# First expert layer in f16 halves with unit scales, third layer in three float32r passes, ReLU in place in PSUM, other orders

**Profiler page.** How to read it: one execution, slowest core, us unless ns; L and a number is a source line. 1 busy time by engine, 2 the same in 40 slices (tenths; PEclk the granted TensorE clock), 3 DMA queues, 4 the chain that set the end, 5 groups by cost and what they waited for, 6 DMA issues and landing times. The chain is left out here.

```text
span 130.8 us, 1886 instructions; the slowest of 8 cores (128.0 to 130.8 us)
## 1 busy us (share of the span) xinstructions
PE 122.6 (94%) x531; PEld 81.2 (62%) x533; DVE 102.2 (78%) x324; ACT 74.8 (57%) x167; POOL 31.3 (24%) x41
## 2 busy tenths in 40 slices
PE   5899987989999999999999999999899999999990
PEld 2373774848577756665788666866475766667540
DVE  1379489898899999899899967999996698453922
ACT  3104029956568778827793565574792778626530
POOL 3840807234235030007503030030700000300030
PEclk9999999999999999999999999999999999999998
DMA  4899960000000000000000020000002000020002
GB/s 116 181 281 326 334 223 1 5 0 0 0 0 3 0 3 0 5 0 0 0 0 5 0 80 0 0 3 0 0 3 80 5 0 0 0 80 0 0 0 80
DMA packets 2601, 5.93 MB, mean 45 GB/s; under 512 B 288, under 2 KB 544, under 8 KB 2592
## 3 DMA queue, kind: packets, MB, share of 16 engines
q1 hardware_dynamic: 2592, 5.82, 14.4%
HBM read 4.77 MB, written 1.05 MB: 44 GB/s over the span
## 5 line engine op out<-in xcount | busy, mean ns | idle before, releaser
L495 PE MATMUL Y<-h,eo 128*128 128x512 f32 x64 | 31.6, 600 | 0.6 <-DVE h L815 0.5
L602 ACT ACTIVATE h_relu<-Z,t_col,s_col 128x512 f32<-128x512 f32 x32 | 24.1, 774 | 6.4 <-PE Z L487 6.2
L806 DVE SCALAR_TENSOR_TENSOR h_lo<-Z,h_hi 128x512 fp32r<-128x512 f32 x32 | 21.9, 686 | 6.4 <-ACT h_hi L594 6.1
L594 ACT ACTIVATE h_hi<-Z 128x512 fp32r<-128x512 f32 x32 | 19.1, 596 | 13.0 <-PE Z L474 12.3
L815 DVE TENSOR_TENSOR h<-h_relu,route 128x512 f32<-128x512 f32 x32 | 23.2, 744 | 3.4 <-PE Y L495 2.1
L470 PE MATMUL Z<-x_hi,e_hi 128*128 128x512 f32 x32 | 16.1, 502 | 0.2 <-DVE h_lo L806 0.2
L484 PE MATMUL Z<-h_hi,e_hi 128*128 128x512 f32 x32 | 16.0, 500 | 0.0
L495 PEld LDWEIGHTS Y<-h,eo 128*128 128x128 f32 x64 | 11.2, 189 | 7.1 <-issue 3.9
L370 PE MATMUL Y<-steady 128*128 128x512 bf16 x35 | 12.7, 515 | 1.6 <-DVE steady L623 1.5
L872 POOL TENSOR_TENSOR residual<-residual,y_bias 128x512 f32<-128x512 f32 x4 | 5.6, 1404 | 30.7 <-ACT residual L576 30.7
L487 PE MATMUL Z<-h_lo,e_hi 128*128 128x512 f32 x32 | 12.8, 400 | 0.2 <-DVE h_lo L806 0.2
(11 more groups left out here) (146 smaller groups left out, 211.2 us busy)
## 6 DMA issues: line engine op xcount, KB each, us to landing
tok_in<-in_tok_dram SPq DMA_DIRECT2D x3, 384.0 KB, 11.2
xt<-in_xt_dram SPq DMA_DIRECT2D x4, 256.0 KB, 9.2
out_dram<-out_sb SPq DMA_DIRECT2D x4, 256.0 KB, 2.0
e1t<-in_e1t_dram SPq DMA_DIRECT2D x1, 512.0 KB, 10.1
e<-in_e_dram SPq DMA_DIRECT2D x1, 512.0 KB, 10.7
eo<-in_eo_dram SPq DMA_DIRECT2D x1, 512.0 KB, 11.7
packed<-in_pack_dram SPq DMA_DIRECT2D x1, 393.0 KB, 7.1
tok_in<-in_tok_dram SPq DMA_DIRECT2D x1, 256.0 KB, 5.3
```

The lines of the kernel that those rows point to most:

```text
L495: pe.matmul(Y[:, :], eo[:, e, :], h2[d][:, :], start=(e == 0), stop=(e == NE - 1)).then_inc(s.y_done, 1)
L594: act.activation(h1_hi[d][:, :], Z1[:, i % 2, :], ACT.Relu).then_inc(s.h1_ready, 1)
L602: act.activation(h2_relu[i % RELU_DEPTH][:, :], Z2[:, i % 2, :], ACT.Relu, bias=t_col[:, 1, e:e + 1], scale=s_col[:, 1, e:e + 1]).then_inc ...
L806: dve.scalar_tensor_tensor(h1_lo[d][:, :], Z1[:, i % 2, :], 0.0, h1_hi[d][:, :].bitcast(F32), ALU.max, ALU.subtract).then_inc(s.h1_lo_read ...
```

**Old kernel.**

- time, median of 3 (lowest to highest): 132.82 us (132.81 to 132.96)
- the profiled execution, its own time: 132.95 us
- span of its slowest core (all cores): 130.8 us (128.0 to 130.8)
- PE matmul busy: 122.6 us, 94%
- VectorE (DVE) busy: 102.2 us, 78%
- ScalarE (ACT) busy: 74.8 us, 57%
- GpSimd (POOL) busy: 31.3 us, 24%
- granted TensorE clock, by core: 0.983 to 1.000

**Task.**

```python
x = x + gnn(layernorm(x), adj, ...)          # attention in blocks of 64, MLP of three layers, layer norm
x = x + ffn(layernorm(x), ...)

def ffn(x, ...):                             # 8 experts, all applied to every token
    feat = jnp.mean(x, axis=0)
    w = jax.nn.softmax(feat @ Wr + br, axis=-1)
    h = jnp.einsum('bfd,edh->bfeh', x, W1) + b1
    h = jax.nn.relu(_bn(h, g1, be1, m1, v1))
    h = jnp.einsum('bfeh,ehk->bfek', h, W2) + b2
    h = jax.nn.relu(_bn(h, g2, be2, m2, v2))
    y = jnp.einsum('bfeh,ehd->bfed', h, Wo) + bo
    return jnp.einsum('bfed,fe->bfd', y, w)
```

**Change tried.** The weights of L1 are scaled by 1 over a unit, one number per hidden feature (from the absolute sums of its weights and its norm), and L1's weights and activations are split in f16 halves; the second layer's weights are multiplied by the unit on GpSimd. L3 now splits its weights and activations in float32r halves and makes three passes: ScalarE makes the high halves, GpSimd the low halves. The second ReLU is written back into its PSUM bank, and VectorE's product with the router weight reads it there; the next L2 into that bank now waits for this product instead of the ReLU. All four orders are new.

```diff
-RELU_DEPTH = 4
+Q_DEPTH = 3
+RANGE_1 = 2.0 ** -10
...
-        e1_hi = sb("e1_hi", [P, NE, P], F32R)
-        e1_lo = sb("e1_lo", [P, NE, P], F32R)
+        e1_hi = sb("e1_hi", [P, NE, P], F16)
+        e1_lo = sb("e1_lo", [P, NE, P], F16)
...
+        eo_hi = sb("eo_hi", [P, NE, P], F32R)
+        eo_lo = sb("eo_lo", [P, NE, P], F32R)
...
-        x_hi = sbs(2, "x_hi", [P, N], F32R)
-        x_lo = sbs(2, "x_lo", [P, N], F32R)
+        x_hi = sbs(2, "x_hi", [P, N], F16)
+        x_lo = sbs(2, "x_lo", [P, N], F16)
...
-        h2_relu = sbs(RELU_DEPTH, "h2_relu", [P, N])
-        h2 = sbs(DEPTH, "h2", [P, N])
+        h2 = sbs(Q_DEPTH, "h2", [P, N])
+        h2_hi = sbs(DEPTH, "h2_hi", [P, N], F32R)
+        h2_lo = sbs(DEPTH, "h2_lo", [P, N], F32R)
...
                     if i >= 2:
-                        pe.wait_ge(s.h2_relu_ready, i - 1)
+                        pe.wait_ge(s.h2_ready, i - 1)
                     pe.wait_ge(s.h1_ready, i + 1)
...
                 if name == "L3":
                     g, e, d = i // NE, i % NE, i % DEPTH
                     if i == 0:
-                        pe.wait_ge(s.eo_landed, 16)
+                        pe.wait_ge(s.eo_lo_ready, 2)
                     if e == 0 and g >= 1:
                         pe.wait_ge(s.out_ready, g)
-                    pe.wait_ge(s.h2_ready, i + 1)
-                    pe.matmul(Y[:, :], eo[:, e, :], h2[d][:, :], start=(e == 0), stop=(e == NE - 1)).then_inc(s.y_done, 1)
+                    pe.wait_ge(s.h2_hi_ready, i + 1)
+                    pe.matmul(Y[:, :], eo_hi[:, e, :], h2_hi[d][:, :], start=(e == 0), stop=False)
+                    pe.matmul(Y[:, :], eo_lo[:, e, :], h2_hi[d][:, :], start=False, stop=False)
+                    pe.wait_ge(s.h2_lo_ready, i + 1)
+                    pe.matmul(Y[:, :], eo_hi[:, e, :], h2_lo[d][:, :], start=False, stop=(e == NE - 1)).then_inc(s.y_done, 1)
...
+                if name == "e1_abs":
+                    act.wait_ge(s.e1_landed, 16)
+                    for e in range(i * NE // 2, (i + 1) * NE // 2):
+                        done = act.activation(e1_abs[:, e, :], e1t[:, e, :], ACT.Abs, accum_out=sizes1[:, e:e + 1])
+                    done.then_inc(s.e1_sized, 1)
+                if name == "bn_abs":
+                    act.wait_ge(s.t_ready, 1)
+                    act.activation(abs_col[:, 0, :], s_col[:, 0, :], ACT.Abs, scale=2.0 * RANGE_1).then_inc(s.bn_abs_ready, 1)
+                    act.activation(abs_col[:, 1, :], t_col[:, 0, :], ACT.Abs, scale=2.0 * RANGE_1).then_inc(s.bn_abs_ready, 1)
                 if name == "e1_fold":
-                    act.wait_ge(s.e1_offset_ready, 1)
+                    act.wait_ge(s.scale1_ready, 1)
+                    act.wait_ge(s.offset1_ready, 1)
                     for e in range(i * NE // 2, (i + 1) * NE // 2):
                         done = act.activation(e1t[:, e, :], e1t[:, e, :], ACT.Identity, bias=offset1[:, e:e + 1],
-                                              scale=s_col[:, 0, e:e + 1])
+                                              scale=scale1[:, e:e + 1])
...
                 if name == "e2_hi":
-                    act.wait_ge(s.e2_landed, 16)
+                    act.wait_ge(s.e2_scaled, i + 1)
                     act.activation(half_of(e2_hi, i), half_of(e2, i), ACT.Copy).then_inc(s.e2_hi_ready, 1)
+                if name == "eo_hi":
+                    act.wait_ge(s.eo_landed, 16)
+                    act.activation(half_of(eo_hi, i), half_of(eo, i), ACT.Copy).then_inc(s.eo_hi_ready, 1)
...
                     act.wait_ge(s.z2_done, i + 1)
-                    if i >= RELU_DEPTH:
-                        act.wait_ge(s.h2_ready, i - RELU_DEPTH + 1)
-                    act.activation(h2_relu[i % RELU_DEPTH][:, :], Z2[:, i % 2, :], ACT.Relu, bias=t_col[:, 1, e:e + 1],
+                    act.activation(Z2[:, i % 2, :], Z2[:, i % 2, :], ACT.Relu, bias=t_col[:, 1, e:e + 1],
                                    scale=s_col[:, 1, e:e + 1]).then_inc(s.h2_relu_ready, 1)
+                if name == "h2_hi":
+                    act.wait_ge(s.h2_ready, i + 1)
+                    if i >= DEPTH:
+                        act.wait_ge(s.y_done, i - DEPTH + 1)
+                    act.activation(h2_hi[i % DEPTH][:, :], h2[i % Q_DEPTH][:, :], ACT.Copy).then_inc(s.h2_hi_ready, 1)
...
                 if name == "offset":
 
 
                     dve.wait_ge(s.e1_summed, 1)
+                    dve.wait_ge(s.e1_sized, 2)
                     dve.wait_ge(s.t_ready, 1)
-                    dve.tensor_tensor(sums1[:, :], sums1[:, :], s_col[:, 0, :], ALU.mult).then_inc(s.c_step, 1)
-                    dve.wait_ge(s.c_step, 1)
-                    dve.tensor_tensor(sums1[:, :], t_col[:, 0, :], sums1[:, :], ALU.subtract).then_inc(s.c_step, 1)
-                    dve.wait_ge(s.c_step, 2)
-                    dve.tensor_scalar(offset1[:, :], sums1[:, :], 1.0 / P, None, ALU.mult).then_inc(s.e1_offset_ready, 1)
+                    dve.wait_ge(s.bn_abs_ready, 2)
+                    dve.tensor_tensor(part1[:, :], sums1[:, :], s_col[:, 0, :], ALU.mult).then_inc(s.part1_ready, 1)
+                    dve.tensor_tensor(sizes1[:, :], sizes1[:, :], abs_col[:, 0, :], ALU.mult).then_inc(s.sizes1_scaled, 1)
+                    dve.wait_ge(s.part1_ready, 1)
+                    dve.tensor_tensor(rest1[:, :], t_col[:, 0, :], part1[:, :], ALU.subtract).then_inc(s.rest1_ready, 1)
+                    dve.wait_ge(s.sizes1_scaled, 1)
+                    dve.scalar_tensor_tensor(size_col[:, :], sizes1[:, :], 1e-30, abs_col[:, 1, :], ALU.max, ALU.add
+                                             ).then_inc(s.size_ready, 1)
+                    dve.wait_ge(s.rest1_ready, 1)
+                    dve.wait_ge(s.size_ready, 1)
+                    dve.reciprocal(unit_col[:, :], size_col[:, :]).then_inc(s.unit_ready, 1)
+                    dve.wait_ge(s.unit_ready, 1)
+                    dve.tensor_tensor(scale1[:, :], s_col[:, 0, :], unit_col[:, :], ALU.mult).then_inc(s.scale1_ready, 1)
+                    dve.scalar_tensor_tensor(offset1[:, :], rest1[:, :], 1.0 / P, unit_col[:, :], ALU.mult, ALU.mult
+                                             ).then_inc(s.offset1_ready, 1)
...
                 if name == "h2":
-                    g, e, d = i // NE, i % NE, i % DEPTH
+                    g, e = i // NE, i % NE
                     dve.wait_ge(s.h2_relu_ready, i + 1)
                     if e == 0:
                         dve.wait_ge(s.route_ready, g + 1)
-                    if i >= DEPTH:
-                        dve.wait_ge(s.y_done, i - DEPTH + 1)
-                    dve.tensor_tensor(by_batch(h2[d]), by_batch(h2_relu[i % RELU_DEPTH]),
+                    if i >= Q_DEPTH:
+                        dve.wait_ge(s.h2_lo_ready, i - Q_DEPTH + 1)
+                    dve.tensor_tensor(by_batch(h2[i % Q_DEPTH]), Z2[:, i % 2, :].rearrange("p (b q) -> p b q", q=C),
                                       route[g % 2][:, e, :].unsqueeze(1).broadcast_to([P, NB, C]), ALU.mult
                                       ).then_inc(s.h2_ready, 1)
...
+                if name == "e2_scale":
+                    if i == 0:
+                        pool.wait_ge(s.e2_landed, 16)
+                        pool.wait_ge(s.size_ready, 1)
+                    pool.tensor_tensor(half_of(e2, i), half_of(e2, i),
+                                       size_col[:, i * NE // 2:(i + 1) * NE // 2].unsqueeze(2).broadcast_to([P, NE // 2, P]),
+                                       ALU.mult).then_inc(s.e2_scaled, 1)
+                if name == "eo_lo":
+                    pool.wait_ge(s.eo_hi_ready, i + 1)
+                    pool.tensor_tensor(half_of(eo_lo, i), half_of(eo, i), half_of(eo_hi, i).bitcast(F32), ALU.subtract
+                                       ).then_inc(s.eo_lo_ready, 1)
+                if name == "h2_lo":
+                    pool.wait_ge(s.h2_hi_ready, i + 1)
+                    if i >= DEPTH:
+                        pool.wait_ge(s.y_done, i - DEPTH + 1)
+                    pool.tensor_tensor(h2_lo[i % DEPTH][:, :], h2[i % Q_DEPTH][:, :], h2_hi[i % DEPTH][:, :].bitcast(F32),
+                                       ALU.subtract).then_inc(s.h2_lo_ready, 1)
...
+    warm.7 wprep warm.2 fdot.0 fdot.1 warm.6 fdot.2 warm.6 turn.0 warm.4 turn.1 warm.2 mix.0 mix.1 mlp1.0 mlp1.1
+    mlp2.0 zmix.0 mlp2.1 zmlp.0 zmix.1 turn.2 zmlp.1 e1_turn.0 mix.2 warm.2 mlp1.2 mlp2.2 e1_turn.1 zmix.2 warm.2
+    x_turn.0 warm.2 x_turn.1 zmlp.2 warm.2 L1.0 L1.1 router.0 L1.2 L1.3 L2.0 rw_turn.0 L2.1 y_bias.0 route.0 L1.4
+    L1.5 L2.2 x1_turn.0 L2.3 L3.0 fdot.3 L1.6 L2.4 x_turn.2 L1.7 L2.5 L3.1 L3.2 L1.8 L1.9 L2.6 router.1 turn.3 L3.3
...
+    consts bn_rstd rstd_a.0 rstd_a.1 rstd_a.2 rw_zero xb.0 rstd_b.0 rstd_b.1 rstd_c.0 rstd_c.1 rstd_a.3 e2_scale.0
+    e2_scale.1 e2_lo.0 rstd_b.2 xb.1 e2_lo.1 eo_lo.0 eo_lo.1 h2_lo.0 rstd_c.2 h2_lo.1 h2_lo.2 h2_lo.3 xb.2
```

(86 more changed lines are left out.)

**Outcome.** New time over old: 0.976, so faster.

The changed kernel took 129.84 us (median of 4 runs, 129.23 to 129.95), the kernel before 132.87 us beside it: ratio 0.976, 95% interval 0.973 to 0.979, 3.0 us faster. The span of the slowest core in the profile went from 130.8 to 127.5 us.

The account below looks back on a forecast made before the run. The prediction took TensorE to bound the kernel from about 30 us on. From 132.8 us it took off 7.0 us of TensorE work and gave back 2.5 us, forecasting 128.3 us, range 125.8 to 131.6.

Parts of the forecast that it names:

- 5.1 us: Third layer: three float32r passes (0.70 us) replace a full f32 product (0.86 us), 0.16 us less in each of 32 steps.
- sized at 1.9 us: First layer: f16 passes instead of float32r save 0.02 us each, 3 times 32 passes.
- The sum of 7.0 us less work: TensorE: 5.1 us saved in the third layer and 1.9 us in the first, together 7.0 us less to do.
- I give back 2.5 us: Whole kernel: 2.5 us of the 7.0 us saving lost to TensorE waits, small steps at the start and a longer end.
- ScalarE and VectorE running short in the middle: Expert steps: added work puts both above 90% busy, so TensorE waits now and then; part of the 2.5 us.
- second-layer bank: Two-deep Z banks: the second, now held until VectorE has multiplied, makes TensorE wait now and then; no size of its own.
- four more small steps of the unit scales: Start: the scale of expert weights needs four more small steps; no size of its own within the 2.5 us.
- The product itself gets safer: VectorE's router-weight product: with a PSUM source it should escape the stretch from 0.68 to 1.78 us beside GpSimd operations.
- Scores, probabilities and x1: These operations were said to stay exposed to a GpSimd that is busier; no size given.

**Why the prediction was right, and which step missed.**

It forecast 128.3 us, range 125.8 to 131.6, faster with 0.86; measured were 129.84 us against 132.87 for the kernel before.

The main cause is TensorE time. A third-layer product in full f32 costs 0.86 us, three float32r passes cost 0.70 us, and TensorE has almost no gaps where these products stand. The forecast had 5.1 us for it; on core 0 the third layer's passes fell from 27.5 to 22.3 us. With that layer alone put back to full f32 the kernel took 134.0 us, 1.0 us more than before the change (133.0 beside it): the whole gain hangs on it. The Trainium skill's page "FP8 and Floating Point Precision", section "TensorE Precision Notes", says that true f32 makes four passes through the array; the trace agrees, 0.86 us being four times the 0.216 us of an f16 pass.

The f16 halves of the first layer were sized at 1.9 us, from a pass of 0.21 against 0.23 us. They saved 1.5 us of TensorE work (22.3 to 20.8), as a pass takes 0.216 us or a little more instead of 0.233. In the time they are worth 0.9 us: with this layer alone back in float32r the kernel took 130.7 us. The rest of the saving turned into waits for other engines.

The sum of 7.0 us less work was right to 0.2 us: the work between the first product of layer one and the last of layer three fell from 89.7 to 82.9 us. What missed is "I give back 2.5 us" and where it put that. It was 3.8 us (6.8 saved, 3.0 seen), and hardly any of it comes from ScalarE and VectorE running short in the middle, which the forecast named first. They are nearly as full there as it said (89% and 87% between 50 and 120 us, where it had put over 90%), yet TensorE's waits between start and end went from 2.9 to 2.5 us. The forecast also named the second-layer bank, which is held until VectorE has multiplied. After 50 us no second-layer product waits more than 0.15 us.

What was given back lies at the two ends. In the first 16 us of the expert steps TensorE waits 3.8 us instead of 1.3, mostly for VectorE's router features, router weights and low half of h1 and for GpSimd's low half of the second layer's weights (four waits, 3.2 us), and it starts those steps 1.1 us later against their data, behind eight graph products that the new list moves right ahead of them, and two warm-ups. At the end the last of four back-to-back GpSimd subtractions costs 0.5 us. These make 2.5 + 1.1 + 0.5, less 0.4 in the middle, 3.7 us, which is the 3.8 within rounding.

At the start the forecast named only the four more small steps of the unit scales. Without any unit scales the kernel took 130.1 us, its four early waits were the same to 0.01 us and it started as late against its data, so these steps cost nothing. GpSimd's 32 subtractions cost nothing in the middle: without them the waits there stayed at 2.5 us. The whole kernel was no faster without them (129.9 us), as the 0.5 us won at the end was lost again at the start, where a small VectorE operation took 0.98 instead of 0.16 us beside another GpSimd operation and TensorE waited behind it.

This leaves the new orders, with VectorE nearly full at the start, as the likeliest cause of the early waits; that was not shown by itself. A kernel with the statistics of the next part moved behind the router's features and logits, and the second layer's low weights made earlier, took 132.3 us, so the order can move this start, there by 2.4 us, of which some 1.6 are passes at the lower clock after one wait of 3.4 us. No order that wins the 2.5 us back was tried. One step of the new order is no free choice, as lists and semaphores show: the third second-layer product needs the bank of the first, which is now free only after the product with the router weight. So TensorE must spread the router weights before it: this matmul stood behind the sixth second-layer product and now stands behind the second. TensorE waits 0.85 us for the router weights just ahead of there. The held bank may thus have a price at the start after all; no run separates it.

"The product itself gets safer" was right, and more important than the forecast made it. With the second ReLU written to SBUF again, and all else as changed, the kernel took 142.3 us: the product with the router weight then stands still beside GpSimd's subtractions, up to 1.78 us instead of 0.69. Scores, probabilities and x1, which the forecast called exposed, were not seen to stretch in the changed kernel; four small operations were, to at most 0.55 us. They stay exposed all the same: in the kernel with the ReLU in SBUF one scores product took 1.48 us instead of 0.43, and the router weights' spreading 1.80 instead of 0.69, with a TensorE wait of 1.8 us behind it.

**What to carry to other kernels.**

Price a pass by the distance between starts, kind by kind; where TensorE is the bound, a full f32 product of 512 columns (0.86 us) is worth splitting into three float32r passes (0.70 us) if two other engines have some 40 us and 20 us free for the halves. When work is handed to GpSimd, first move one source of each hot two-source VectorE operation to PSUM: here that decided between 129.8 and 142.3 us. After a change in the amounts of work look at the first and last steps, where the pipeline is not yet or no longer full; here the middle hid all of the added work.

**What the runs showed of the hardware that was not expected.**

A float32r pass of 512 columns takes 0.233 us and an f16 pass 0.216 us, though each is one matmul in the trace; a full f32 product is two of 0.43 us.

GpSimd also stretched VectorE operations with one f32 source in SBUF: a copy of 64 columns from 0.20 to 1.09 us, and a scaling of 8 columns from 0.23 to 1.19 us. Small operations on a chain of waits are hit as hard as large ones: in the kernel without GpSimd's 32 subtractions an operation of 4 columns took 0.98 us instead of 0.16 beside another GpSimd operation, and TensorE waited 0.5 us more behind it.

After a TensorE wait of 3.4 us the granted clock fell to its lower level, 1.2 GHz, and f16 passes took 0.43 us. It fell about 1 us after TensorE had resumed (at 42.67 us), not during the wait, and the slow passes lasted from about 43.8 to 47.2 us.
